# Adjacency loads issued by two engines instead of one

### Which function is being tuned?

```python
# x: 8192 x 64, adj: 8192 x 8192, u: 8192 x 64, all float32; P_DROP = 0.1
keep = (u >= P_DROP).astype(x.dtype)
x_drop = x * keep / (1.0 - P_DROP)
h = x + jnp.matmul(adj, x_drop)
m = jnp.mean(h, axis=-1, keepdims=True)
v = jnp.var(h, axis=-1, keepdims=True)
out = (h - m) / jnp.sqrt(v + 1e-5)
```

### Which lines change?

SyncE issues slots 0 and 2 of each half chunk, and ScalarE slots 1 and 3. Both wait for the same count of turned half chunks, and both raise the same semaphore of the ring's place. ScalarE's copies stand between its issues: those of the spread x after the loads of every second chunk of the first group, those of a group's sums after the loads of chunk 1 of the next group. The loads of x and u that ScalarE issues stay ahead of all these.

```diff
--- before.py
+++ after.py
@@ -132,26 +132,30 @@
                           h[:, b * 512:(b + 1) * 512].rearrange("p (w f) -> p w f", f=E * D)).then_inc(last_stored[b], 16)
             eng.wait_ge(last_stored[b], 16)
 
+        def load_half(eng, g, c, i, slots):
+            n = (g * C + c) * HALVES + i
+            if n >= RING:
+                eng.wait_ge(half_turned, n - RING + 1)
+            for v in slots:
+                dst = adj_in[:, (n % RING) * UH + v, :].rearrange("p (e k) -> p e k", e=E)
+                landed = last_loaded[v] if n == LAST else adj_loaded[n % RING]
+                eng.dma_start(dst, adj_v[g, i * UH + v, :, :, c * KC:(c + 1) * KC]).then_inc(landed, 16)
+
         @block.sync
         def _(sp):
-            def load_half(g, c, i):
-                n = (g * C + c) * HALVES + i
-                if n >= RING:
-                    sp.wait_ge(half_turned, n - RING + 1)
-                for v in range(UH):
-                    dst = adj_in[:, (n % RING) * UH + v, :].rearrange("p (e k) -> p e k", e=E)
-                    landed = last_loaded[v] if n == LAST else adj_loaded[n % RING]
-                    sp.dma_start(dst, adj_v[g, i * UH + v, :, :, c * KC:(c + 1) * KC]).then_inc(landed, 16)
-
             for g in range(G):
                 for c in range(C):
                     for i in range(HALVES):
-                        load_half(g, c, i)
+                        load_half(sp, g, c, i, range(0, UH, 2))
             store_last(sp, 1)
 
         @block.scalar
         def _(act):
             load_x(act, 0)
+
+            def load_odd(g, c):
+                for i in range(HALVES):
+                    load_half(act, g, c, i, range(1, UH, 2))
 
             def copy_spread(s):
 
@@ -167,12 +171,19 @@
                     dst = sums[:, :].rearrange("f (n q r) -> f q n r", q=Q, r=B)[:, q]
                     nc.scalar.activation(dst, acc[q][:, :].rearrange("f (n r) -> f n r", r=B), COPY).then_inc(sums_copied, 1)
 
-            for s in range(STEPS):
-                copy_spread(s)
-            copy_sums(0)
-            for g in range(1, G - 1):
-                act.wait_ge(agg_ready, 2 * g)
-                copy_sums(g)
+            load_odd(0, 0)
+            copy_spread(0)
+            for c in range(1, C):
+                load_odd(0, c)
+                if c % 2 == 0:
+                    copy_spread(c // 2)
+            for g in range(1, G):
+                for c in range(C):
+                    load_odd(g, c)
+                    if c == 1:
+                        if g > 1:
+                            act.wait_ge(agg_ready, 2 * (g - 1))
+                        copy_sums(g - 1)
             act.wait_ge(agg_ready, 2 * (G - 1))
             act.wait_ge(chunk_used, G * C)
             for b in range(2):
```

### What does the profiler show before the change?

How to read it: one execution, slowest core, us unless ns; L and a number is a source line. 1 busy time by engine, 2 the same in 40 slices (tenths; PEclk the granted TensorE clock), 3 DMA queues, 4 the chain that set the end, 5 groups by cost and what they waited for, 6 DMA issues and landing times.

```text
span 748.6 us, 18192 instructions
## 1 busy us (share of the span) xinstructions
PE 552.2 (74%) x8512; PEld 216.1 (29%) x8512; DVE 603.8 (81%) x427; ACT 25.2 (3%) x49; POOL 34.9 (5%) x36
## 2 busy tenths in 40 slices
PE   1269788687887766867888787687779787668784
PEld 0023222232333222322244232222224332223333
DVE  1588987888879987888878988788887997788875
ACT  1011100111000000000010000000000000000000
POOL 4000000000000300000000040000000040000001
PEclk9998989899989899889899988989899888999987
DMA  9999999999999999999999999999999999999951
GB/s 292 361 387 387 387 386 387 382 379 386 386 385 385 379 388 386 386 386 383 387 386 377 383 389 387 386 381 383 386 386 386 383 379 391 387 384 386 387 203 29
DMA packets 143770, 275.91 MB, mean 369 GB/s; under 512 B 8400, under 2 KB 11472, under 8 KB 143696
## 3 DMA queue, kind: packets, MB, share of 16 engines
q1 hardware_dynamic: 139792, 268.73, 97.9%
q0 software_dynamic: 1296, 4.72, 1.9%
q10 hardware_dynamic: 2608, 1.31, 0.6%
HBM read 272.63 MB, written 2.10 MB: 367 GB/s over the span
## 4 chain that ended last, share of the span: by engine, by line
DMA 56%; DVE 27%; SPq 11%; issue 4%; PE 3%; DVEq 0%
DMA adj_in<-adj 56%; DVE adj_t L201 25%; SPq L144 11%; PE acc L315 1%; PE acc L332 1%; DVE stats L226 1%; DVE mean_var L230 0%; DVE h L286 0%; PE spread L341 0%; DVE h L220 0%; DVE sums L117 0%; DVE var_eps L244 0%; DVEq L60 0%; DVEq L197 0%; DVE var_eps L233 0%
## 5 line engine op out<-in xcount | busy, mean ns | idle before, releaser
L201 DVE STREAM_TRANSPOSE adj_t<-adj_in 128x2048 f32<-128x2048 f32 x254 | 571.7, 2290 | 119.0 <-DMA adj_in<-adj 118.9
L315 PE MATMUL acc<-adj_t,x_rep 32*64 32x512 f32 x8064 | 520.5, 668 | 169.8 <-DVE adj_t L201 169.8
L315 PEld LDWEIGHTS acc<-adj_t,x_rep 32*64 32x64 f32 x8064 | 192.9, 149 | 493.2 <-issue 276.5
L375 POOL TENSOR_TENSOR rstd<-var_eps,neg_half 128x16 f32<-128x16 f32 x3 | 8.8, 2931 | 580.6 <-DVE var_eps L233 580.6
L160 ACT ACTIVATE x_rep<-spread 128x512 f32<-128x512 f32 x32 | 16.5, 602 | 157.9 <-PE spread L300 157.9
L300 PE MATMUL spread<-x_rep,sel 32*128 32x512 f32 x64 | 10.1, 702 | 15.5 <-DVE x_rep L188 15.5
L168 ACT ACTIVATE sums<-acc 128x512 f32<-128x512 f32 x12 | 6.2, 602 | 378.4 <-PE acc L315 378.4
L341 PEld LDWEIGHTS spread<-fold,sums 128*128 128x128 f32 x128 | 14.8, 192 | 6.3 <-issue 6.3
L341 PE MATMUL spread<-fold,sums 128*128 128x64 f32 x128 | 15.7, 277 | 1.0 <-DVE sums L117 1.0
L188 DVE SCALAR_TENSOR_TENSOR x_rep<-x_rep,x_sb 128x1024 f32<-128x1024 f32 x4 | 4.8, 1194 | 14.2 <-DMA x_rep<-u 14.2
L414 POOL TENSOR_TENSOR rstd<-var_eps,neg_half 128x8 f32<-128x8 f32 x2 | 3.3, 1650 | 124.7 <-DVE var_eps L244 124.7
(11 more groups left out here) (17 smaller groups left out, 17.7 us busy)
## 6 DMA issues: line engine op xcount, KB each, us to landing
adj_in<-adj SPq DMA_DIRECT2D x512, 512.0 KB, 7.9
x_sb<-x POOLq DMA_DIRECT2D x3, 512.0 KB, 12.2
x_rep<-u POOLq DMA_DIRECT2D x3, 512.0 KB, 13.8
out<-h POOLq DMA_DIRECT2D x3, 512.0 KB, 7.3
x_sb<-x ACTq DMA_DIRECT2D x1, 512.0 KB, 5.2
x_rep<-u ACTq DMA_DIRECT2D x1, 512.0 KB, 13.0
out<-h ACTq DMA_DIRECT2D x1, 256.0 KB, 2.3
out<-h SPq DMA_DIRECT2D x1, 256.0 KB, 2.3
```

The source lines that it names most:

```text
L201: last = nc.vector.transpose(dst[:, e], src[:, e])
L315: last = nc.tensor.matmul(acc[r][half * D:(half + 1) * D, :], x_rep[part, c * (W // C) + w, q, half * D:(half + 1) * D], adj_t[part, c % 2 ...
L375: nc.gpsimd.tensor_tensor(rstd[:, :], var_eps[:, :], neg_half[:, :], ALU.pow).then_inc(rstd_ready, 1)
```

### How long did it take before?

| | before |
|---|---|
| median of 3 runs | 748.01 us (747.85 to 748.11) |
| the profiled execution's own time | 750.63 us |
| its span in the profile | 748.6 us |
| VectorE busy | 603.8 us (81%) |
| TensorE matmul busy | 552.2 us (74%) |
| ScalarE busy | 25.2 us (3%) |
| queue of the adj loads, share of 16 DMA engines | 97.9%, 268.73 MB |
| mean granted TensorE clock | 0.887 |

### Did it help?

New time over old: 1.0064, so slower.

The changed kernel takes 753.5 us (median of 6 runs, 750.97 to 754.61) against 748.08 us for the kernel before in the same rounds. The ratio is 1.0064, with a 95% interval of 1.0043 to 1.0086: slower by 0.6%. The forecast was 748.5 us, most likely within 0.2% of before, with a range of 744.5 to 753.0 us. The measured 753.5 us is 0.5 us past the top of that range; the ratio times the 748.01 us known when it was made gives 752.8 us, just inside it.

A forecast was written before the change was run, and what follows sets the result against it. The prediction took DMA transfers of adj to bound the kernel where the change acts. It summed 748.0 us before, 0 from fewer issues and 0.5 (start: 0 to 1) to 748.5 us, range 744.5 to 753.0.

The forecast's parts named there:

- What bounds the kernel: From 30 to 720 us, transfers bind: DMA engines move 384 to 387 GB/s; the change removes no byte and no packet.
- the halved number of SyncE's issues: In the adj stream, issue time is already hidden, four issues fitting in a half chunk's 5.4 us; expected gain 0 us.
- Whether the rate with two queues is the same: Over the adj stream, two queues sharing the engines at 387 GB/s was unshown; 1% either way would be 7 us.
- the queues should not run dry: In the adj stream, three half chunks are 16.3 us of transfers and VectorE frees one every 5.4 us, covering late issues.
- ScalarE's late issues: Copies between ScalarE's adj issues delay them 2.4 us, within the 6.3 us backlog left while a half is turned.
- The start: At the start, x and u ahead of ScalarE's odd slots land the first half chunk some 3 us later, costing 0 to 1 us.
- The strongest way to slower: At the end, SyncE's queue stays ahead, half chunks complete 2.7 us later, TensorE's last 17.1 us start later: 751.2 us; slower 0.35.
- The tail of the last slots: At the end, slots 2 and 3 land together; VectorE may finish up to 1.4 us later, hidden behind TensorE's work.

### Why was the prediction right or wrong?

The forecast was 748.5 us, and the kernel took 753.5 us, 0.64% more than before, at the upper edge of the range of 744.5 to 753.0 us. That it lies so near is luck: the range had been widened for a change of the transfer rate as a whole, and that did not come.

**What bounds the kernel: right.** Transfers bound it and the change took nothing off them. In most stretches both kernels move 384 to 387 GB/s, and the halved number of SyncE's issues gained nothing, as forecast.

**Whether the rate with two queues is the same: right where work is queued.** The Trainium skill, "DMA: Bandwidth & Descriptors", section "Issuing engines are not separate DMA queues", says that transfers issued by several engines run on the same 16 DMA engines and interleave, and that only issue time is saved. This case's traces agree: 384 GB/s with two queues and 385 with one from 200 to 400 us. The time was lost in short stretches, in which two queues ran short of work, and a little at the end, where loads were complete in another order.

**The step that failed: "the queues should not run dry".** The prediction took two whole half chunks, 10.8 us of transfers, to be left while VectorE turns one in 4.5 us, put ScalarE's late issues inside that margin, and added nothing to the sum for a shortage. Measured, the changed kernel moved less than the kernel before in short stretches: 1.1 us of transfers in the first 60 us, 1.0 us from 420 to 438 us, where VectorE also works on row statistics, and 0.6 us from 612 to 618 us. Its transfers ended 3.3 us later, and TensorE's second-last chunk started 3.7 us later (720.50 against 716.77 us). The margin was smaller than two half chunks even with one queue: when VectorE started on the first half of the last chunk, 1.28 of the 2.10 MB of the other half were left to move, and 1.18 MB in the changed kernel. With two queues a half chunk is whole only when the later queue is done, and ScalarE's loads landed 10.0 us after issue against SyncE's 8.1 us.

**The start: too small.** The prediction let the first half chunk land some 3 us later, behind x and u on ScalarE's queue, at a cost of 0 to 1 us. VectorE started on it 10.6 us later (27.01 against 16.39 us) and then turned the first four half chunks back to back, to 44.7 us. By 60 us this had cost 1.1 us of transfers. With x on one queue and u on the other the rate over the first 60 us was 350 GB/s, as before the change (349), and yet that kernel took 752.05 us against 749.47 us. So the start is a part of the loss and not the main one.

**The main cause is that two queues share the adj loads.** All four kernels with three places in the ring in which each half chunk is split between the queues, the changed one and three variants of it, have ratios of 1.0051 to 1.0064 to the kernel before. With x on one queue and u on the other it was 1.0052, with x and u both on SyncE's 1.0051, and with ScalarE's copies moved to where they need not wait for TensorE 1.0056. With all loads on one queue the loss is nearly gone: 1.0006 when SyncE issues x, u and all of adj, and 1.0014 when ScalarE issues all of it with every copy between its issues. So neither the engine nor the copies nor x and u explain the result. Whole half chunks issued by the two engines in turn were no way out: 755.5 us in one run. So the split of a half chunk is not needed for the loss, but with a single run this is a hint and not shown.

**Shortage or order.** In the changed kernel the loss is nearly all shortage: 3.3 us of the 3.7 us are transfers that came late, and only 0.3 us come from 0.10 MB more of the later half chunk having been moved ahead of its turn. With room for a fourth half chunk the shortage is mostly gone (385 GB/s from 200 to 400 us with one queue and with two, transfers ended 0.6 us apart), and still two queues took 752.41 us against 749.1 us. There the order is the larger part: ScalarE's loads landed 3.0 us after SyncE's, 0.47 MB more had been moved ahead of its turn, and the second-last chunk was complete 2.5 us later. Why two queues run short with three places is argued from this and not shown by itself: more queued bytes removed the shortage.

**The strongest way to slower: right that the start of TensorE's last work is what pays, wrong in origin, near in size by luck.** The prediction's rival said that SyncE's queue stays a half chunk ahead to the end, each half chunk is complete 2.7 us later, and TensorE's last 17.1 us start that much later, giving 751.2 us. That start was 3.7 us later. But it was late for want of transfers and not because SyncE's queue was ahead, and the 1 MB of x and u was not the origin: moved to the other queue it left ScalarE's loads the later ones (9.8 against 8.1 us) and the ratio at 1.0051.

**The tail of the last slots: as forecast, hidden.** VectorE's last transposes still run without a gap behind the half chunk before, and TensorE is still on the chunk before (until 729.3 us in the changed kernel).

**What is left.** The medians are 5.4 us apart and the start of TensorE's last two chunks 3.7 us. The time of the chunk before the last varies with the granted clock, 7.13, 8.82 or 10.09 us in the profiles, so up to 3 us of any run's time are of this kind. The changed kernel's profile, near its median, had 8.82 us. If the usual run of the kernel before has 7.13 us, this is the missing 1.7 us; that is an estimate, as its profile, with 10.09 us, was of a run 2.6 us above its median. Beside the later variants the kernel before took 749.47 us in the median of 25 runs and 748.75 us in that of 16, so a part of the 0.64% may be such luck. Whether the change makes a low clock there more likely was not settled. Nor was it settled why ScalarE's queue is the later one in every kernel that splits the half chunks: its pair of issues takes slightly longer, and its slots are the second and the fourth, but no run separated these from the way the DMA engines take turns. When each engine issued whole half chunks in turn, ScalarE's loads were not the later ones (7.4 against 7.6 us). The runs with two queues also scatter more, 749.29 to 757.9 us with one of x and u on each, than those of the kernel before beside them, 747.88 to 751.71 us.

### What carries over to other kernels?

When transfers are the bound and the issuing engine keeps up, as here, a second queue gains nothing, and it changes the order in which loads are complete. The buffer is ready when the later queue is done, so count the backlog from that moment and not from the bytes issued. If two engines must issue, look at the two issue-to-landing times, and at how much is left to move when the last buffers are complete. In this kernel a deeper ring took away most of the shortage and not the lag.

### What did the runs show of the hardware that was not expected?

- Two queues issued for by the same count of finished half chunks do not stay level: in every kernel with three places that split the half chunk ScalarE's loads landed later than SyncE's, by 1.7 to 2.4 us in the medians of the whole run, and with four places by 3.0 us. Moving ScalarE's copies so that both engines issue within 0.4 us of each other did not end this. With x and u ahead on SyncE's queue ScalarE's first six loads were the earlier ones (13.7 against 22.7 us in the first 20 us), and yet ScalarE's took longer from 20 us on (8.4 against 7.4 us from 20 to 40 us).
- A single queue on ScalarE lands its loads as soon as one on SyncE: 7.7 against 7.9 us, with all of ScalarE's copies between its issues, and 749.77 us against 748.75 us in all.
- Bytes of later loads are moved ahead of their turn in one queue too: 0.82 of 2.10 MB with three places and 1.25 MB with four, when VectorE starts on the half chunk before. With two queues it is 0.92 and 1.72 MB.
